# Group 0 of a transformer block: rotation in PSUM, fp32 q, k and v, and group 1's rotation moved behind group 0's second norm

### What is the reference?

```python
def ada_rms(x, t, w, tw):
    n = x * rsqrt(mean(square(x), axis=-1, keepdims=True) + 1e-6)
    return n * (w * (1.0 + t @ tw.T))[:, None, :]

h = ada_rms(x, time_emb, ln1_w, ln1_tw)
q, k, v = h @ Wq.T, h @ Wk.T, h @ Wv.T          # q: 8 heads of 32, k and v: one head of 32
q, k = apply_rope(q, pos_ids), apply_rope(k, pos_ids)
attn = softmax(q k^T / sqrt(32))                # within each sequence of 32 tokens
x = x + (attn @ v) @ Wo.T
h = ada_rms(x, time_emb, ln2_w, ln2_tw)
return x + (silu(h @ Wg.T) * (h @ Wu.T)) @ Wd.T
```

### What was edited?

In group 0 the q, k, v products are single fp32 matmuls instead of three fp32r ones, and so are those of groups 1 to 3; the splits of `hx` and `wqkv` are gone. The mean squares of group 0 come from ScalarE squares of the transposed input, summed by TensorE. For groups 0 and 1 VectorE reads q, k and v straight from PSUM, scales by the norm in the same instruction (`turn_b`, `turn_a`, `spread_v_tile`), rotates in place in PSUM, and puts the transposed k into PSUM as well. `h2` stays in PSUM. The scaling before the second norm goes to ScalarE, the rotation tables of groups 2 and 3 go to GpSimd, and the split of the second half of `wd` goes to VectorE. All of group 1's rotation comes behind group 0's `low_x2`. Three matmuls on zeros precede TensorE's first work, an early Exp loads ScalarE's table, and the order of some loads differs.

```diff
+            sp.dma_start(xk[:, 0:2 * CT, :], x_tok[:, 0:2 * CT]).then_inc(in_xk[0], 16)
             sp.dma_start(wgu[:, 0:2, :], w_gu[:, 0:2]).then_inc(in_wgu[0], 16)
...
-            for n in range(2, 4):
+            for n in range(1, 4):
                 sp.dma_start(wgu[:, 2 * n:2 * n + 2, :], w_gu[:, 2 * n:2 * n + 2]).then_inc(in_wgu[n], 16)
             for n in range(2):
                 sp.dma_start(wd[:, 4 * n:4 * n + 4, :], w_d[:, 4 * n:4 * n + 4]).then_inc(in_wd[n], 16)
+            sp.dma_start(xk[:, 2 * CT:TILES, :], x_tok[:, 2 * CT:TILES]).then_inc(in_xk[1], 16)
             for g in range(GROUPS - 1):
                 sp.wait_ge(final_ready, CT * (g + 1))
                 sp.dma_start(out_v[:, bass.ds(g * CT, CT), :], xk[:, bass.ds(g * CT, CT), :]).then_inc(out_done, 16)
...
+        def ring(n):
+            return ps_gu[:, n].rearrange("p u t -> p (u t)")
+        def own(c):
+            return (ps_s[:, :], ring(RING - 1))[c]
...
+        def bank_x(g, c, n):
+            if g == 0:
+                return own(c)[:, HIDDEN:2 * HIDDEN].rearrange("p (k n) -> p k n", k=KH)
+            return ps_t[:, :].rearrange("p (k n) -> p k n", k=KH)[:, :, span(c, n, P)]
         def bank_qkv(g, c):
-            if g == 0:
-                return ps_a[:, c, 0:QKV]
-            return (ps_d[:, :, :].rearrange("p c n -> p (c n)"),
-                    ps_gu[:, RING - 1].rearrange("p u t -> p (u t)"))[c][:, 0:QKV]
-        sums = (ps_d[:, 0, :], ps_a[:, 1, 0:HIDDEN])
+            return ((ps_a[:, 0, :], ps_a[:, 1, :]), (ps_d[:, :], ps_t[:, :]),
+                    (ring(0), ring(1)), (ps_a[:, 0, :], ps_a[:, 1, :]))[g][c][:, 0:QKV]
+        def bank_kT(g, c):
+            return ((ps_a[:, 0, :], ps_a[:, 1, :]), (ps_d[:, :], ps_t[:, :]))[g][c][:, QKV:QKV + HD]
+        sums = (ps_d[:, 0:HIDDEN], ps_a[:, 1, 0:HIDDEN])
...
+            def busy(n):
+                for _ in range(n):
+                    pe.matmul(ps_d[:, 0:HIDDEN], zero[:, 0:P], zero[:, :], start=True, stop=True)
...
+            def sum_squares(c):
+                pe.wait_ge(sqT_ready, c + 1)
+                pe.wait_ge(const_ready, 1)
+                for k in range(KH):
+                    mm = pe.matmul(ss_ps(c), sqT[:, k, span(c, 1, P)], one[:, :], start=(k == 0), stop=(k == KH - 1))
+                mm.then_inc(ssT_ready, 1)
             def qkv(g, c):
-                if g > 1:
-                    pe.wait_ge(qkv_copied, CT * (g - 2) + c + 1)
-                maker, before = (0, 0) if g == 0 else (1, CT)
-                pe.wait_ge(hx_hi, done(g, c, 1))
-                for step, (x, w) in enumerate(((hx_h, wqkv_h), (hx_l, wqkv_h), (hx_h, wqkv_l))):
-                    if step == 1:
-                        pe.wait_ge(hx_lo[maker], done(g, c, 1) - before)
-                    for k in range(KH):
-                        if g == 0 and step == 0:
-                            pe.wait_ge(wqkv_hi, k + 1)
-                        if g == 0 and step == 2:
-                            pe.wait_ge(wqkv_lo, k + 1)
-                        mm = pe.matmul(bank_qkv(g, c), x[:, g, k, span(c, 1, P)], w[:, k, :],
-                                       start=(step == 0 and k == 0), stop=(step == 2 and k == KH - 1))
+                if g == 0:
+                    pe.wait_ge(hx_ready[0], c + 1)
+                    pe.wait_ge(in_wqkv, 16)
+                else:
+                    pe.wait_ge(hx_ready[1], CT * g)
+                if (g, c) == (1, 1):
+                    pe.wait_ge(mod_ready[0], 1)
+                    pe.wait_ge(ms1_ready, CT)
+                if (g, c) == (2, 1):
+                    pe.wait_ge(mod_ready[1], 1)
...
+            pe.wait_ge(zero_ready, 1)
+            busy(3)
             norm_scale(0)
+            sum_squares(0)
             qkv(0, 0)
+            sum_squares(1)
...
+            def halves(ap):
+                return ap.rearrange("p (h d) -> p h d", d=HD)
+            def turn_b(g, c):
+                t = g * CT + c
+                dve.wait_ge(rstd1_ready, t + 1)
+                dve.wait_ge(sin_ready, 3)
+                dve.wait_ge(qkv_ready, t + 1)
+                if g:
+                    dve.wait_ge(qk_ready, CT * (g - 1) + c + 1)
+                q, b = halves(bank_qkv(g, c)[:, 0:QK]), halves(rot_b[:, c, :])
+                for half in range(2):
+                    to, frm = span(half, 1, HALF), span(1 - half, 1, HALF)
+                    ins = dve.scalar_tensor_tensor(out=b[:, :, to], in0=q[:, :, frm], scalar=rstd1[:, t:t + 1],
+                                                   in1=sin[:, half, t, :].unsqueeze(1).broadcast_to([P, HEADS + 1, HALF]),
+                                                   op0=ALU.mult, op1=ALU.mult)
+                ins.then_inc(rotb_ready, 1)
+            def turn_a(g, c):
+                t = g * CT + c
+                dve.wait_ge(rotb_ready, t + 1)
+                q = bank_qkv(g, c)[:, 0:QK].rearrange("p (h d) -> p h d", d=HALF)
+                dve.scalar_tensor_tensor(out=q, in0=q, scalar=rstd1[:, t:t + 1],
+                                         in1=cos[:, t, :].unsqueeze(1).broadcast_to([P, 2 * (HEADS + 1), HALF]),
+                                         op0=ALU.mult, op1=ALU.mult).then_inc(rot_ready, 1)
+            def join(g, c):
+                dve.wait_ge(rot_ready, done(g, c, 1))
+                dve.tensor_tensor(qk_rot[:, c, :], bank_qkv(g, c)[:, 0:QK], rot_b[:, c, :], ALU.add).then_inc(qk_ready, 1)
+            def turn_tile(g, c):
+                dve.wait_ge(qk_ready, done(g, c, 1))
+                if g:
+                    dve.wait_ge(scores_ready, CT * (g - 1) + c + 1)
+                dve.transpose(bank_kT(g, c), qk_rot[:, c, HEADS * HD:QK]).then_inc(qkT_ready, 1)
+                dve.transpose(qkT[:, c, 0:HEADS * HD], qk_rot[:, c, 0:HEADS * HD])
+            def spread_k_tile(g, c):
+                dve.wait_ge(qkT_ready, done(g, c, 1))
+                dve.tensor_tensor(kbd[:, c, :, :], bank_kT(g, c).unsqueeze(1).broadcast_to([P, BPT, SEQ]),
+                                  mask.unsqueeze(2).broadcast_to([P, BPT, SEQ]), ALU.mult).then_inc(kbd_ready, 1)
+            def spread_v_tile(g, c):
+                t = g * CT + c
+                if g:
+                    dve.wait_ge(ctx_ready, CT * (g - 1) + c + 1)
+                dve.scalar_tensor_tensor(out=vbd[:, c, 0:VB].rearrange("p (b d) -> p b d", b=BPT),
+                                         in0=bank_qkv(g, c)[:, QK:QKV].unsqueeze(1).broadcast_to([P, BPT, HD]),
+                                         scalar=rstd1[:, t:t + 1], in1=mask.unsqueeze(2).broadcast_to([P, BPT, HD]),
+                                         op0=ALU.mult, op1=ALU.mult).then_inc(vbd_ready, 1)
...
+            def add_attention(g, c):
+                dve.wait_ge(proj_ready, done(g, c, 1))
+                if g == 0:
+                    dve.wait_ge(in_xk[0], 16)
+                else:
+                    dve.wait_ge(ss1_ready, CT * g)
+                x = xk[:, g * CT + c, :]
+                dve.tensor_tensor(x, bank_p(g, c), x, ALU.add).then_inc(x2_ready, 1)
             def modulate_x2(g, c, n):
                 dve.wait_ge(xnT_ps, done(g, c, n))
                 if g == 0:
                     dve.wait_ge(mod_ready[1], 1)
-                if g:
-                    dve.wait_ge(h2_hi, CT * g)
-                t = bank_t(g, c, n).rearrange("p (k n) -> p k n", k=KH)
-                dve.tensor_tensor(by_batch(h2, c, n), by_batch(t, c, n), per_batch(mod[1], g, c, n),
-                                  ALU.mult).then_inc(h2_ready, n)
+                x = by_batch(bank_x(g, c, n))
+                dve.tensor_tensor(x, x, per_batch(mod[1], g, c, n), ALU.mult).then_inc(h2_ready, n)
             def low_x2(g, c, n):
                 sl = span(c, n, P)
                 dve.wait_ge(h2_hi, done(g, c, n))
-                dve.tensor_tensor(h2_l[:, :, sl], h2[:, :, sl], h2_h[:, :, sl].bitcast(F32),
+                dve.tensor_tensor(h2_l[:, :, sl], bank_x(g, c, n), h2_h[:, :, sl].bitcast(F32),
                                   ALU.subtract).then_inc(h2_lo, n)
...
+            def low_down(n):
+                sl = slice(4 * n, 4 * n + 4)
+                dve.wait_ge(wd_hi, n + 1)
+                dve.tensor_tensor(wd_l[:, sl, :], wd[:, sl, :], wd_h[:, sl, :].bitcast(F32),
+                                  ALU.subtract).then_inc(wd_lo[n], 1)
...
@@ -663,63 +702,52 @@
                                          op0=ALU.mult, op1=ALU.add).then_inc(final_ready, 1)
-            angles(False)
+            angles_1()
+            dve.tensor_copy(vbd[:, :, VB:VB + BPT], mask.unsqueeze(1).broadcast_to([P, CT, BPT])).then_inc(ones_ready, 1)
             modulation()
-            for c in range(CT):
-                modulate_x(c)
-            dve.tensor_copy(vbd[:, :, VB:VB + BPT], mask.unsqueeze(1).broadcast_to([P, CT, BPT])).then_inc(ones_ready, 1)
-            low_x(0)
-            angles(True)
-            mean_square_1(0)
```

(173 more changed lines are left out.)

330 lines of the change are left out of this document (126 added, 204 removed).

### What did one profiled run look like?

How to read it: one execution, slowest core, us unless ns; L and a number is a source line. 1 busy time by engine, 2 the same in 40 slices (tenths; PEclk the granted TensorE clock), 3 DMA queues, 4 the chain that set the end, 5 groups by cost and what they waited for, 6 DMA issues and landing times.

```text
span 121.7 us, 2393 instructions
## 1 busy us (share of the span) xinstructions
PE 104.9 (86%) x768; PEld 100.5 (83%) x768; DVE 86.7 (71%) x207; ACT 53.0 (44%) x140; POOL 53.5 (44%) x59
## 2 busy tenths in 40 slices
PE   0658487983977999979999999999999999999991
PEld 0548366863867999969999999999999999999990
DVE  0587985789999976986889598688947453756411
ACT  4083578651951493143137624224562422455300
POOL 0065787756399429734033543402344231244610
PEclk9999869999687699999999999999999999999999
DMA  3999995000000000000000200000020000020011
GB/s 93 241 296 416 424 422 229 7 3 0 5 0 0 0 3 0 5 0 0 0 5 0 86 3 0 5 0 0 0 86 5 0 3 0 16 78 0 3 37 54
DMA packets 3421, 7.69 MB, mean 63 GB/s; under 512 B 592, under 2 KB 1616, under 8 KB 3408
## 3 DMA queue, kind: packets, MB, share of 16 engines
q1 hardware_dynamic: 3120, 7.25, 16.3%
q10 hardware_dynamic: 288, 0.27, 1.1%
HBM read 6.47 MB, written 1.05 MB: 62 GB/s over the span
## 4 chain that ended last, share of the span: by engine, by line
PE 63%; DVE 19%; issue 6%; DMA 4%; ACT 3%; POOL 1%; SPq 1%; DVEq 0%; POOLq 0%
PE ps_gu L367 34%; DVE kbd L562 4%; DMA wqkv<-in_w_qkv 4%; PE ps_s L305 4%; PE ps_a L264 3%; PE ps_a L262 3%; PE ps_a L263 3%; PE ps_d L262 3%; PE ps_d L263 3%; PE ps_d L264 3%; PE ps_a L330 2%; DVE rot_b L526 2%; DVE qkT L556 1%; PE ps_t L340 1%; PE ps_s L340 1%
## 5 line engine op out<-in xcount | busy, mean ns | idle before, releaser
L953 POOL TENSOR_TENSOR hf_l<-hf,hf_h 128x256 fp32r<-128x256 f32 x32 | 24.3, 758 | 45.5 <-ACT hf_h L853 45.5
L367 PE MATMUL ps_gu<-h_h,wgu_h 128*128 128x256 f32 x128 | 28.1, 302 | 0.2 <-ACT h_h L825 0.2
L367 PE MATMUL ps_gu<-h_h,wgu_l 128*128 128x256 f32 x128 | 26.6, 291 | 0.0
L367 PE MATMUL ps_gu<-h_l,wgu_h 128*128 128x256 f32 x128 | 26.6, 290 | 0.0
L846 ACT ACTIVATE th<-ps_gu 128x256 f32<-128x256 f32 x32 | 12.2, 382 | 24.9 <-PE ps_gu L367 24.8
L853 ACT ACTIVATE hf_h<-hf 128x256 fp32r<-128x256 f32 x32 | 13.2, 412 | 20.0 <-DVE hf L657 20.0
L367 PEld LDWEIGHTS ps_gu<-h_h,wgu_h 128*128 128x128 f32 x128 | 21.0, 200 | 0.6 <-ACT h_h L825 0.4
L648 DVE SCALAR_TENSOR_TENSOR sg<-th,ps_gu 128x256 f32<-128x256 f32 x32 | 13.3, 417 | 11.2 <-ACT th L846 10.8
L367 PEld LDWEIGHTS ps_gu<-h_l,wgu_h 128*128 128x128 f32 x128 | 20.8, 199 | 0.0
L367 PEld LDWEIGHTS ps_gu<-h_h,wgu_l 128*128 128x128 f32 x128 | 20.7, 199 | 0.0
L657 DVE TENSOR_TENSOR hf<-sg,ps_gu 128x256 f32<-128x256 f32 x32 | 13.4, 418 | 0.8
(11 more groups left out here) (117 smaller groups left out, 208.4 us busy)
## 6 DMA issues: line engine op xcount, KB each, us to landing
wgu<-in_w_gu SPq DMA_DIRECT2D x4, 512.0 KB, 10.4
wd<-in_w_d SPq DMA_DIRECT2D x2, 512.0 KB, 12.6
xk<-in_x_tok SPq DMA_DIRECT2D x1, 768.0 KB, 10.1
out_x<-xk SPq DMA_DIRECT2D x3, 256.0 KB, 2.2
pb<-in_pack_b SPq DMA_DIRECT2D x1, 576.0 KB, 8.5
xt<-in_xT SPq DMA_DIRECT2D x1, 512.0 KB, 9.2
wqkv<-in_w_qkv SPq DMA_DIRECT2D x1, 320.0 KB, 5.0
pa<-in_pack_a SPq DMA_DIRECT2D x1, 288.0 KB, 3.1
```

The lines of the kernel that those rows point to most:

```text
L367: mm = pe.matmul(ps_gu[:, n % RING, part, :], w[:, m, span(part * KH + k, 1, P)], h[:, k, :], start=(step == 0 and k == 0), stop=(step == ...
L953: pool.tensor_tensor(hf_l[:, m], hf[:, m], hf_h[:, m].bitcast(F32), ALU.subtract).then_inc(hf_lo, 1)
```

### How long did it take before?

| What | Value |
|---|---|
| time, median of three | 124.03 us |
| profiled execution, span | 121.7 us |
| busy: TensorE / VectorE / ScalarE / GpSimd | 104.9 / 86.7 / 53.0 / 53.5 us |
| TensorE busy share and granted clock, 20 to 26 us | 5.13 of 6 us, 1.00 |
| the same, 26 to 31 us | 2.56 of 5 us, 1.00 |
| the same, 31 to 37 us | 4.60 of 6 us, 0.72 |
| the same, 37 to 46 us | 8.61 of 9 us, 0.81 |
| the same, 56 to 106 us | 50.0 of 50 us, 1.00 |
| one VectorE pass over 128x256 with an operand in PSUM (L657) | 0.418 us mean |

### What happened to the run time?

Change in run time: -3.3%.

The changed kernel takes 119.66 us (median of four runs, 119.34 to 121.29), the kernel before 124.56 us beside it (123.91 to 125.49): a ratio of 0.967, with a 95% interval of 0.958 to 0.976. The profiled execution spans 117.4 us against 121.7. Executions of one kernel differ by up to about 5%, and a profile shows one of them; the changed kernel's is its fastest (119.34 us).

What follows compares the result with a forecast made beforehand. VectorE's chain was taken to bound the kernel until TensorE never rests, from 56 us. Scores 5.5 us earlier, less perhaps 0.5 for fp32 and possible further losses, were counted as 6.0 in all: 118.0 us, 8 in 10 between 115.3 and 121.3.

Steps and rivals of the forecast that it cites:

- group 1's scores 5.5 us earlier: Group 1's scores on TensorE were to begin near 31.9 us instead of 37.39, 5.5 us earlier.
- 0.5 for the fp32 products: On TensorE, q, k and v in fp32 were to cost perhaps 0.5 us.
- further losses: The low clock and VectorE's queue behind the scores might eat some of the gain; no size given.
- The strongest way to the other side: GpSimd also holds VectorE passes mixing PSUM and SBUF: rotation 10 us instead of 5.2, scores about 38.5, time about 125.5 us.
- The term for one hold (2.0 us): VectorE's 2.42 us scaling before the first MLP chunk, held by GpSimd's weight split; moving it to ScalarE gives 2.0 us.
- 1.3 for the rotation and mean squares leaving VectorE: Group 1's early rotation and the mean squares leaving VectorE between the attention and h2 give about 1.3 us.
- The head (1.2 us): Before the rotation at 11.83 us: no split of x and no tables there, an estimated gain of 1.2 us.
- Group 1's rotation wholly behind h2: On VectorE behind h2: two tiles of six passes, about 0.43 us each, 5.2 us, before group 1's scores.
- the wait of about 2 us: TensorE still waits about 2 us for group 1's scores, so the low clock there stays.

### Why was the prediction nearly right, and where its sum was off?

The forecast was 118.0 us, with 115.3 to 121.3 as the range; 119.66 was measured, 4.9 us less than before where 6.0 were forecast. The 6.0 did not follow from the forecast's own terms: they make group 1's scores 5.5 us earlier, take off 0.5 for the fp32 products and then name only further losses, so the sum is 5.0 at most. In the profiles the scores came 5.1 us earlier and the end 4.3.

**The main cause.** Two things shorten the way to the point where TensorE is never idle: VectorE's passes are no longer held by GpSimd, and q, k and v are single fp32 products, with their splits gone. The forecast put the gain on the first. The timed runs put most of it on the second. The fp32 products alone, in the kernel before, gave 120.79 us against 124.81, a ratio of 0.968 (0.986 by the fastest runs), though holds of 2.42, 2.20 and 2.29 us are still in that trace; the whole change has 0.967. With three fp32r products put back into the changed kernel, and no pass held between the rotation and the scores, it took 122.88 us, a ratio of 0.994 (0.988 to 1.000) to the kernel before. So freeing the passes without the fp32 products was worth about 0.6%, and what it adds to them is not clear of the noise in the timed runs.

**The holds are real, and the change removes them.** GpSimd splits the MLP weights in instructions of 2.3 to 2.4 us. In the kernel before, arithmetic passes of VectorE that work in SBUF alone last until such an instruction ends: the scaling before the second norm 2.42 us, two kbd passes (which spread k into a block-diagonal tensor) 2.47 and 1.96, for about 0.3 of work. Transposes from SBUF to SBUF are not held (0.47 us at 34.79, under a split). With the splits cut to 8 columns (the low parts of the MLP weights left out of the result) the kernel before takes 118.10 us instead of 123.93; that is the price of the splits there, with the later waits and slow matmuls that hang on them. The changed kernel removes the holds of this stretch by giving VectorE's passes an operand in PSUM and the scaling to ScalarE. Summed over the first 50 us, what VectorE's passes last beyond the shortest pass of the same line and shape falls from 10.2 to 1.1 us (passes counted that last over 0.2 us too long); it is 9.0 with the fp32 products alone and 1.1 in the changed kernel with split products. That group 1's passes are free is seen directly: 0.25 us for each kbd pass while GpSimd splits from 28.00 to 35.06. The strongest way to the other side, that passes with an operand in PSUM are held too and the rotation takes 10 us, did not come. This reading of the traces was right. The Trainium skill agrees, in "GPSIMD Engine Reference", section "Key points": GpSimd shares its SBUF interfaces with VectorE, and contention is with instructions in a two-port mode or with two SBUF inputs. "Trainium Architecture — The Big Picture", section "What this means for kernel authors", in the Trainium skill too, calls it an exclusive lock and not a split of the bandwidth; splits in pieces of 256 columns bear it out, with holds of about 0.5 us each instead of 2.1.

**The term for one hold (2.0 us) does not stand by itself.** The forecast added holds as if each could be taken away alone. With the scaling alone on ScalarE, the next pass in SBUF, part of group 1's rotation, lasts 2.22 us instead of 0.45, and the kernel takes 125.75 us against 124.81. With k alone in PSUM, the scores come 3.1 us behind the first MLP chunk instead of 6.4, but TensorE then waits 1.60 us behind a held pass on v (2.56 us, 2.24 before), and the kernel takes 123.60. What is gained at one hold is lost at the next; the change frees all of them.

**The fp32 products were booked as a cost (0.5 us) and carry most of the gain.** This is the step that was wrong, though the total hides it. At full pace a tile's q, k, v take 1.08 us from start to start as two fp32 matmuls (14.50 to 15.58 in the changed kernel), and 1.06 as six fp32r ones (26.47 to 27.53 in the same kernel with split products). Nothing is lost on TensorE, and the splits of x and of the weights leave ScalarE, VectorE and GpSimd. In the trace with the fp32 products alone, the way from the rotation to the first MLP chunk is 1.1 us shorter and that from there to the scores 1.9 us, the latter because a kbd pass comes just before a split instead of under it. Without them in the changed kernel the path of group 0 goes through TensorE: the transposes of the probabilities wait 1.6 us behind q, k, v matmuls at the slow pace, and a VectorE free of holds gains little.

**From the rotation to the first MLP chunk, 3.3 us were forecast (2.0 for the hold, 1.3 for the rotation and mean squares leaving VectorE) and 3.2 measured, in part by luck.** The hold gives 2.1. A mean-square pass there took 0.68 us before, for 0.16 of work, so about 0.5 is of the kind forecast. The early rotation gives almost nothing: put back into VectorE's waits, it makes this way 0.1 us longer. That leaves about 0.6 us, and here the pace of TensorE comes in, on which the forecast had no term. In the profile of the changed kernel it is slow only to about 13 us. In three other profiles of kernels with the same fp32 products and zero matmuls it was slow to 18 or 20 us, and this way took 19.0 to 19.9 us without any hold on it, about as much as the 19.1 of the kernel before with its hold; with four more matmuls on zeros it took 15.8 to 16.0 in all three profiles. So the pace of the head is worth about 3 us on this way, more than the hold. All six profiles with split products are slow to 19 us or more. Why the slow pace ends where it does is open.

**The head (1.2 us) gave 0.7 in the two profiles.** The rotation starts at 11.11 us instead of 11.83. This is one execution each: four other profiles with the head of the kernel before start it at 12.21 to 13.03, three others with the changed head at 9.85 to 10.79, so the forecast's 1.2 is not refuted. In the changed kernel it waits 1.91 us for group 0's q, k, v, which took 2.50 us at half of TensorE's later pace. Four more matmuls on zeros in TensorE's waits before it made that 1.24 us and the start 10.02; the time, 119.04 us, cannot be told from 119.66. The Trainium skill has this in "TensorE: Matmul & The Clock Gate", section "What's actually happening": the throttled state is the default and activity releases it. The trace agrees in the durations; the column of the granted clock reads 1.00 at this point in the changed kernel, so only the durations show it.

**Group 1's rotation wholly behind h2 was the dearer place.** The forecast had it there at 5.2 us and the scores at 31.9; 4.8 us and 32.28 were measured, with the wait of about 2 us that it foresaw. But VectorE was busy only 2.24 of 6 us from 20 to 26 us. With the rotation put into these waits (and the zero matmuls kept), the first chunk comes 16.0 us behind the start of the rotation instead of 15.8, and the scores 3.0 us behind the chunk instead of 5.3. TensorE's wait and the slow matmuls behind it go: 117.21 us against 119.04 without. So this place costs about 1.8 us inside a change that gains. Without the four more zero matmuls the move showed no gain (119.69 us), with the head slow in the profiled run.

**What was given back (0.8 us between the scores and the end) was in no term.** The 12 matmuls of an MLP chunk take 1.44 us in the changed kernel and 1.41 before. Between the ninth of the 32 chunks and the last the lead falls from 5.1 to 4.2 us. With the tensors at their old places in SBUF, and no instruction changed, the pace is 1.41 again. In the timed runs this was not seen by itself (120.98 us, head slow in the profiled run).

### What carries over to other kernels?

When a VectorE pass lasts several times its sisters, compare its end with the end of GpSimd's instruction; if they agree, free every arithmetic pass of the stretch that has no operand in PSUM, as behind a single one the next is held. Then look at the other engines: a chain freed of its holds gains little if TensorE's own pace or order comes next. Before work is moved behind a critical chain, look whether the engine has waits inside the chain that would take it; here the same rotation cost 0.1 us there, and about 2 us behind it. Before two profiles are compared, compare how long TensorE runs slow in each. A precision trick that saves nothing on its own engine (three fp32r products against one fp32 one of the same length) may be costing the others a lot.
